# Group zero's projections by pairs of batches, adj row sums in another bank, one v copy on VectorE

**Trace summary.** How to read it: one execution, slowest core, us unless ns; L and a number is a source line. 1 busy time by engine, 2 the same in 40 slices (tenths; PEclk the granted TensorE clock), 3 DMA queues, 4 the chain that set the end, 5 groups by cost and what they waited for, 6 DMA issues and landing times.

```text
span 83.3 us, 1620 instructions; the slowest of 8 cores (81.8 to 83.3 us)
## 1 busy us (share of the span) xinstructions
PE 74.4 (89%) x581; PEld 60.9 (73%) x581; DVE 54.7 (66%) x164; ACT 57.6 (69%) x170; POOL 23.6 (28%) x48
## 2 busy tenths in 40 slices
PE   2999999999979699999999999999999989999700
PEld 1324557866646468799899898999999979999600
DVE  2029983896999986454574766676666644978970
ACT  2502457398999977659599859776977779877710
POOL 5007065995999755410005220000000000000000
PEclk9999999999999999999999999999999999999996
DMA  0899994000000000000000000000000000000042
GB/s 0 163 279 181 279 274 186 8 0 0 0 4 4 8 0 0 0 0 0 0 0 0 0 0 8 0 0 0 0 0 8 0 0 0 0 0 0 20 169 63
DMA packets 1884, 3.44 MB, mean 41 GB/s; under 512 B 339, under 2 KB 1494, under 8 KB 1750
## 3 DMA queue, kind: packets, MB, share of 16 engines
q1 hardware_dynamic: 1590, 3.03, 13.2%
q10 hardware_dynamic: 288, 0.33, 1.7%
HBM read 2.84 MB, written 0.52 MB: 40 GB/s over the span
## 4 chain that ended last, share of the span: by engine, by line
PE 55%; ACT 23%; DVE 11%; DMA 6%; issue 2%; DVEq 0%
PE ps L672 11%; PE ps L740 10%; ACT prob L424 6%; DMA X<-x_in 6%; ACT tanh_c L456 4%; PE ps L752 4%; ACT probT L405 3%; PE ps L604 3%; ACT gate_i L450 3%; PE ps L638 3%; ACT gate_g L450 3%; PE ps L584 2%; PE ps L590 2%; DVE cell L973 2%; DVE ig L963 2%; ACT xn L474 2%
## 5 line engine op out<-in xcount | busy, mean ns | idle before, releaser
L672 PE MATMUL ps<-H,W_lstm 128*128 128x128 f32 (+2 forms) x116 | 18.3, 301 | 0.5 <-DVE H L981 0.4
L672 PEld LDWEIGHTS ps<-H,W_lstm 128*128 128x128 f32 x116 | 15.9, 191 | 1.3 <-DVE H L981 0.9
L740 PE MATMUL ps<-h,W_lstm 128*128 128x128 f32 (+2 forms) x96 | 15.3, 303 | 0.0
L740 PEld LDWEIGHTS ps<-h,W_lstm 128*128 128x128 f32 x96 | 13.5, 191 | 0.3
L456 ACT ACTIVATE tanh_c<-cell 128x256 f32<-128x256 f32 (+2 forms) x22 | 7.9, 360 | 5.8 <-DVE cell L973 3.3
L450 ACT ACTIVATE gate_i<-ps,half_bias 128x256 f32<-128x256 f32 (+2 forms) x22 | 8.9, 406 | 1.7 <-PE ps L740 1.5
L752 PE MATMUL ps<-warm_bf 128*128 128x512 bf16 x23 | 8.2, 510 | 1.6 <-DVE ones L994 1.6
L450 ACT ACTIVATE gate_o<-ps,half_bias 128x256 f32<-128x256 f32 (+2 forms) x22 | 9.3, 424 | 0.0
L450 ACT ACTIVATE gate_g<-ps,bias 128x256 f32<-128x256 f32 (+2 forms) x22 | 9.0, 410 | 0.0
L320 POOL TENSOR_TENSOR rstd<-veps,minus_half 128x2 f32<-128x2 f32 x8 | 5.7, 714 | 7.5 <-DVE veps L855 7.5
L424 ACT ACTIVATE prob<-ps,rmin 128x128 f32<-128x128 f32 x24 | 7.2, 419 | 0.0
(11 more groups left out here) (111 smaller groups left out, 150.8 us busy)
## 6 DMA issues: line engine op xcount, KB each, us to landing
W_lstm<-WihT_in SPq DMA_DIRECT2D x1, 1024.0 KB, 8.4
W_lstm<-WhhT_in SPq DMA_DIRECT2D x1, 768.0 KB, 10.5
out<-prob SPq DMA_DIRECT2D x2, 192.0 KB, 2.0
X<-x_in SPq DMA_DIRECT2D x1, 256.0 KB, 5.7
wqkv<-W_qkv_in ACTq DMA_DIRECT2D x1, 192.0 KB, 5.5
X<-x_in ACTq DMA_DIRECT2D x1, 128.0 KB, 5.0
X<-x_in SPq DMA_DIRECT2D x1, 128.0 KB, 4.8
adj_both<-adj_in SPq DMA_DIRECT2D x1, 128.0 KB, 5.3
```

The costliest lines, as they stand in the source:

```text
L672: l = mm(as_tokens(gate_sums_of(it, gate), it), W_lstm[:, 0, it.p - 1, gate * P:(gate + 1) * P], tokens(it), start=True, stop=it.first)
L740: mm(gate_sums_of(it, gate), W_lstm[:, 1, it.p - 1, gate * P:(gate + 1) * P], before(h2, it), start=False, stop=True).then_inc(gate_sums, 1)
```

**Starting point.**

| | before |
|---|---|
| median of 3 runs | 85.15 us (85.14 to 85.44) |
| profiled execution | 85.2 us, span of the slowest core 83.3 us |
| spans of the 8 cores | 81.8 to 83.3 us |
| granted TensorE clock, by core | 0.986 to 0.995 |
| busy share PE / DVE / ACT / POOL | 89% / 66% / 69% / 28% |
| chain that ended last | PE 55%, ACT 23%, DVE 11%, DMA 6%, issue 2% |

**Task.**

```python
def _L0_gnn_ref(h, W, adj):                 # h: [64, 128, 128], 4 heads of 32
    qkv = (h @ W).reshape(Bn, Nn, 3, H, HEAD_DIM).transpose(2, 0, 3, 1, 4)
    q, k, v = qkv[0], qkv[1], qkv[2]
    mask = jnp.where(adj == 0, -jnp.inf, 0.0)
    scores = jnp.einsum('bhid,bhjd->bhij', q, k) / np.sqrt(HEAD_DIM) + mask
    attn = jax.nn.softmax(scores, axis=-1)
    out = jnp.einsum('bhij,bhjd->bhid', attn, v)
    return out.transpose(0, 2, 1, 3).reshape(Bn, Nn, OUT_DIM)

h = jnp.maximum(_layernorm(x), 0.0)
x = x + _L0_gnn_ref(h, L0_gnn_W, adj)
h = jnp.maximum(_layernorm(x), 0.0)
x = x + _L1_gnn_ref(h, adj, ...)            # two graph convolutions with adj, then LSTMs over windows of 1 to 4 tokens
```

**Change tried.** Group zero is transposed, split and projected by pairs of batches: pair 0 is transposed into bank 4 and pair 1 into bank 7, and a pair's q and k share one bank (5 or 6), read by ScalarE in four pieces of 256 columns. The row sums of adj move from bank 7 to bank 3, ahead of the fourth mask, which waits for their reading. The transposes of group one and v of group zero move behind the scores of group zero. v of group one is copied by VectorE instead of ScalarE, and the transposes of the first probabilities move behind the scores of group one.

```diff
@@ -170,6 +170,7 @@
 
         ps = ctx.enter_context(nc.psum_tensor("ps", [P, 8, BANK], F32))
         PRE_T, PRE_Q, PRE_K, PRE_V = 4, 5, 6, 7
+        PAIR_T, PAIR_QK, SUMS = (PRE_T, PRE_V), (PRE_Q, PRE_K), 3
         V_BANK = (PRE_V, S0[1])
         ON_GPSIMD = ((0, 0), (0, 1), (1, 0))
 
...
@@ -404,17 +406,33 @@
                 act.wait_ge(done, count)
                 a_.activation(to, psum, func).then_inc(ready, 1)
 
-            def read_hT_hi(g):
-                act.wait_ge(xnT_done, g + 1)
-                a_.activation(hT_hi[g][:], ps[:, PRE_T, :], ACT.Relu).then_inc(hT_hi_ready, 1)
-
-            def read_hT(g):
-
-                act.wait_ge(hT_lo_ready, g + 1)
-                a_.activation(hT[g][:], ps[:, PRE_T, :], ACT.Relu).then_inc(hT_ready, 1)
-
-            def read_v(g):
-                read(v_sb[g][:], ps[:, V_BANK[g], :], v_done, g + 1, v_ready)
+            def read_pair_hi(half):
+                act.wait_ge(pair_T_done, half + 1)
+                a_.activation(part(hT_hi[0], half), ps[:, PAIR_T[half], 0:PB * N], ACT.Relu).then_inc(pair_hi_ready, 1)
+
+            def read_pair_hT(half):
+
+                act.wait_ge(pair_lo_ready, half + 1)
+                a_.activation(part(hT[0], half), ps[:, PAIR_T[half], 0:PB * N], ACT.Relu).then_inc(hT_ready, 1)
+
+            def read_pair_qk(half):
+                act.wait_ge(pair_qk_done, half + 1)
+                a_.activation(part(qT[0], half), ps[:, PAIR_QK[half], 0:PB * N], ACT.Copy, scale=-SCALE)\
+                    .then_inc(q_ready, 1)
+                a_.activation(part(kT[0], half), ps[:, PAIR_QK[half], PB * N:2 * PB * N], ACT.Copy)\
+                    .then_inc(k_ready[0], 1)
+
...
             def exp(g, half, bank):
 
...
@@ -489,19 +504,19 @@
             act.wait_ge(wqkv_loaded, 16)
             a_.activation(wqk_hi[:], wqkv[:, 0:2 * D], ACT.Copy).then_inc(wqk_hi_ready, 1)
 
+            read_pair_hi(0)
+            read_pair_hi(1)
             act.wait_ge(sums_done, 1)
-            a_.activation(sums_parts[:], ps[0:ROWS, PRE_V, 0:N], ACT.Copy).then_inc(sums_hi, 1)
-
-            read_hT_hi(0)
-            read_hT(0)
-            read_q(0)
-            read_k()
-            read_v(0)
-            read_hT_hi(1)
-            read_hT(1)
-            read_q(1)
+            a_.activation(sums_parts[:], ps[0:ROWS, SUMS, 0:N], ACT.Copy).then_inc(sums_hi, 1)
+            read_pair_qk(0)
+            read_pair_qk(1)
+            read_pair_hT(0)
+            read_pair_hT(1)
+            read_hT_hi()
+            read_v()
+            read_hT()
+            read_q()
             exp(0, 0, 0)
-            read_v(1)
             exp(0, 0, 1)
             exp_shifted()
             read_probT(0, 0)
@@ -554,32 +569,50 @@
                     l = nc.tensor.transpose(to[:, b * P:(b + 1) * P], src[:, b, :], ident[:])
                 return l
 
-            def norm_T(g):
-
-                if g:
-                    pe.wait_ge(hT_ready, g)
+            def norm_pair_T(half):
+
+                pe.wait_ge(xn_ready, half + 1)
+                for n, b in enumerate(pair(half)):
+                    l = nc.tensor.transpose(ps[:, PAIR_T[half], n * P:(n + 1) * P], xn[0][:, b, :], ident[:])
+                l.then_inc(pair_T_done, 1)
+
+            def norm_T():
+
+                pe.wait_ge(hT_ready, 2)
                 for half in range(2):
-                    pe.wait_ge(xn_ready, 2 * g + half + 1)
+                    pe.wait_ge(xn_ready, half + 3)
                     for b in pair(half):
-                        l = nc.tensor.transpose(ps[:, PRE_T, b * P:(b + 1) * P], xn[g][:, b, :], ident[:])
-                    if g == 0 and half == 0:
-                        warm(2)
+                        l = nc.tensor.transpose(ps[:, PRE_T, b * P:(b + 1) * P], xn[1][:, b, :], ident[:])
                 l.then_inc(xnT_done, 1)
 
-            def project(g):
-
-                pe.wait_ge(hT_hi_ready, g + 1)
+            def project_pair(half):
+
+                both = ((0, slice(0, D)), (PB * N, slice(D, 2 * D)))
+                pe.wait_ge(pair_hi_ready, half + 1)
+                for column, wx in both:
+                    at = ps[:, PAIR_QK[half], column:column + PB * N]
+                    mm(at, wqk_hi[:, wx], part(hT_hi[0], half), start=column == 0, stop=False)
+                    mm(at, wqk_lo[:, wx], part(hT_hi[0], half), start=False, stop=False)
+                pe.wait_ge(pair_lo_ready, half + 1)
+                for column, wx in both:
+                    l = mm(ps[:, PAIR_QK[half], column:column + PB * N], wqk_hi[:, wx], part(hT_lo[0], half),
+                           start=False, stop=column > 0)
+                l.then_inc(pair_qk_done, 1)
+
...
             def value(g):
 
-                pe.wait_ge(hT_ready, g + 1)
+                pe.wait_ge(hT_ready, g + 2)
                 for b in range(GB):
                     l = mm(ps[:, V_BANK[g], b * D:(b + 1) * D], hT[g][:, b * N:(b + 1) * N], wqkv[:, 2 * D:3 * D],
                            start=True, stop=True)
@@ -758,32 +791,36 @@
             warm(9)
             pe.wait_ge(consts, 1)
 
+            norm_pair_T(0)
+            warm(2)
+            norm_pair_T(1)
             pe.wait_ge(adj_loaded, 16)
-            mm(ps[0:ROWS, PRE_V, 0:N], ones[:], adjT, start=True, stop=True).then_inc(sums_done, 1)
-            norm_T(0)
+            mm(ps[0:ROWS, SUMS, 0:N], ones[:], adjT, start=True, stop=True).then_inc(sums_done, 1)
+            pe.wait_ge(wqk_ready, 1)
+            project_pair(0)
+            project_pair(1)
             pe.wait_ge(mask_ready, 1)
-            for bank in range(HEADS):
+            for bank in range(HEADS - 1):
                 put_mask(0, bank)
-            pe.wait_ge(wqk_ready, 1)
-            project(0)
             pe.wait_ge(sums_ready, 1)
+            put_mask(0, HEADS - 1)
+            pe.wait_ge(q_ready, 2)
+            pe.wait_ge(k_ready[0], 2)
+            scores(0)
+            norm_T()
             value(0)
-            norm_T(1)
-            pe.wait_ge(q_ready, 1)
-            pe.wait_ge(k_ready[0], 1)
-            scores(0)
-            project(1)
+            project()
             value(1)
-            pe.wait_ge(q_ready, 2)
+            pe.wait_ge(q_ready, 3)
             put_mask(1, 1)
-            pe.wait_ge(v_ready, 1)
+            pe.wait_ge(v_ready[0], 1)
             put_mask(1, 3)
             pe.wait_ge(k_ready[1], 1)
             put_mask(1, 2)
-            transpose_prob(0, 0, 0)
-            pe.wait_ge(v_ready, 2)
+            pe.wait_ge(v_ready[1], 1)
             put_mask(1, 0)
             scores(1)
+            transpose_prob(0, 0, 0)
             transpose_prob(0, 0, 1)
             transpose_prob(0, 1, 0)
             transpose_prob(0, 1, 1)
@@ -867,10 +904,17 @@
                                          rstd[:, 0, g, b:b + 1], ALU.subtract, ALU.mult)
                 l.then_inc(xn_ready, 1)
 
-            def split_hT(g):
-
-                dve.wait_ge(hT_hi_ready, g + 1)
-                v_.scalar_tensor_tensor(hT_lo[g][:], ps[:, PRE_T, :], 0.0, hT_hi[g][:].bitcast(F32), ALU.max,
+            def split_pair_hT(half):
+
+                dve.wait_ge(pair_hi_ready, half + 1)
+                v_.scalar_tensor_tensor(part(hT_lo[0], half), ps[:, PAIR_T[half], 0:PB * N], 0.0,
+                                        part(hT_hi[0], half).bitcast(F32), ALU.max, ALU.subtract)\
+                    .then_inc(pair_lo_ready, 1)
+
...
             def row_min(g, half):
@@ -886,8 +930,12 @@
                     .then_inc(shifted, 1)
 
             def read_k():
-                dve.wait_ge(k_done, 2)
+                dve.wait_ge(k_done, 1)
                 v_.tensor_copy(kT[1][:], ps[:, PRE_K, :]).then_inc(k_ready[1], 1)
+
+            def read_v():
+                dve.wait_ge(v_done, 2)
+                v_.tensor_copy(v_sb[1][:], ps[:, PRE_T, :]).then_inc(v_ready[1], 1)
 
             def read_probT(g, half):
                 dve.wait_ge(probT_done, 2 * g + half + 1)
@@ -1006,24 +1054,26 @@
             normalize(0, 1)
             dve.wait_ge(adj_loaded, 16)
             v_.tensor_scalar(mask[:], adj_sb, 0.0, MASKED, ALU.is_equal, ALU.mult).then_inc(mask_ready, 1)
+            dve.wait_ge(x_loaded[1], 16)
+            batch_stats(0, 1, 0)
+            split_pair_hT(0)
+            split_pair_hT(1)
+            aggregate(0, 1, 0)
+            add_eps(0, 1, 0)
+            batch_stats(0, 1, 1)
             dve.wait_ge(sums_hi, 1)
             mid = slice(PART, 2 * PART)
-            v_.tensor_tensor(sums_parts[mid, :], ps[mid, PRE_V, 0:N], sums_parts[mid, :].bitcast(F32), ALU.subtract)\
+            v_.tensor_tensor(sums_parts[mid, :], ps[mid, SUMS, 0:N], sums_parts[mid, :].bitcast(F32), ALU.subtract)\
                 .then_inc(sums_ready, 1)
-            dve.wait_ge(x_loaded[1], 16)
-            batch_stats(0, 1, 0)
-            batch_stats(0, 1, 1)
-            aggregate(0, 1, 0)
-            add_eps(0, 1, 0)
-            split_hT(0)
```

(53 more changed lines are left out.)

**Estimate beforehand.** The prediction took the start of group one's exponentials on ScalarE (22.26 us) as the bound: scores ended at 13.5 plus 8.55 us behind them gives 22.05, 0.2 us earlier. Hence 84.95 us, range 84.5 to 85.5.

**After the run.** The kernel needs nearly the same time, 0.36% less.

| | before | after |
|---|---|---|
| median of 10 runs each, run together | 85.35 us (85.14 to 85.47) | 85.02 us (84.69 to 85.34) |
| ratio to before | | 0.9964 (95% interval 0.9948 to 0.998) |
| span of the slowest core in the profiled execution | 83.3 us | 83.2 us |

What follows compares the result with a forecast made beforehand.

Steps and rivals of the forecast that it cites:

- What the time hangs on: Start of group one's exponentials on ScalarE, 22.26 us before; from there ScalarE and TensorE run without slack to the end.
- The scores come 1.7 us earlier: Group zero's scores: half-group reads cost 0.39 us instead of 0.60, so scores end about 13.5 us instead of 15.18.
- Most of it is given back behind the scores: Scores of group zero to exponentials of group one: 8.55 us, 1.5 more than 7.08, leaving exponentials 0.2 us earlier.
- VectorE's row of five operations: Behind group zero's scores: row minimum 1.23, split 0.69, row minimum 1.23, k copy 0.69, v copy 0.69; together 4.5 us.
- Eight transposes instead of four: Behind group one's scores: the first bank's transposes moved there, making two times 0.60 us before the 1.03 us read.
- its own saved v copy does not count: ScalarE ahead of the 1.03 us read: about 0.6 us of new idle time, so saving its v copy gains nothing.
- The way to slower: Fourth mask waits for row sums, or normalized group one is late: scores end near 13.9, 85.5 us; slower chance 0.20.

**Why the prediction was right, and where a step of it missed.**

The main cause, as the traces and the runs show it: the change brings the scores of group zero 1.74 us forward, counted from the landing of x (the head, from the first statistics to the first row minimum, is 9.65 us before and 7.91 after), and the tail, from there to the exponentials of group one, grows by 1.47 us (6.91 to 8.38). From those exponentials on both kernels take the same 61.1 us, so 0.27 us is left, beside the 0.31 us measured (ratio 0.9964). The forecast was 84.95 us and 0.2 us of gain; 85.02 us was measured. That the time is only 0.07 us off owes something to chance: the forecast started from 85.15 us for the kernel before, which took 85.35 in the comparison. The runs with parts of the change, told below, were taken beside 85.56 to 85.58 us for the kernel before, and their differences are against that.

- **What the time hangs on.** The forecast counted back from the start of group one's exponentials and took the rest as without slack. Right: in seven kernels the stretch behind it was 60.8 to 61.1 us, and heads and tails alone put them in the order of their ratios, though two neighbouring pairs of these lie within the noise.
- **The scores come 1.7 us earlier.** Forecast: q and k of both pairs in PSUM by 11.1 us, read by 11.9, scores ended at 13.5. In the trace: 11.24, 11.94 and 13.62, with x 0.17 us later than in the trace before. A ScalarE read of 256 columns took 0.38 us and one of 512 took 0.60, so a half comes sooner, though two of them in a row cost a little more than a whole (0.66 us, 11.28 to 11.94). By the Trainium skill ("ScalarE: Activation LUTs", What ACT_TABLE_LOAD costs) an ACTIVATE with immediate scale and bias takes 186 ns plus 0.833 ns an element. Worked out from that, an estimate is 0.40 us for 256 columns and 0.61 for 512, and the trace agrees. The change also puts the reads of the whole `hT` (the transposed, normalized input) behind those of q and k on ScalarE, where before one of 0.60 us stood ahead of them; what this alone brings is in no run.
- **Two parts that pay only together.** With the new order alone, whole-group q and k, the kernel took 86.47 us (+0.84): TensorE idled 1.04 us for the reads of q and k, which v and the transposes (1.12 and 0.44 us) had covered before. With the pairs alone, in the old order, it took 85.89 us (+0.30): v of group zero waits for a copy of `hT` behind four reads, and stands ahead of the scores. Only with both do the scores end early. The forecast named neither part's own effect.
- **Most of it is given back behind the scores.** Forecast: 8.55 us from the end of the scores to the exponentials instead of 7.08. The chain of waits showed 8.54 (13.62 to 22.16). That the two agree to 0.01 us is in part luck: the last mask, 0.39 us on the chain, was no term of the sum, and the eight transposes took 1.04 us and not 1.20. 1.48 us of the 8.54 are the group one transposes (0.59) and the v products (0.89) that merely changed sides. The Trainium skill ("PSUM — Partial Sum Buffer", Engine vs sequencer instructions) has TensorE's matmuls start and complete in program order; the chain shows these 1.48 us just so, one after the other.
- **VectorE's row of five operations, 4.5 us.** It took 4.48 us (13.68 to 18.16), so the sum was right, but not each part: the first four operations took 3.61 us in a row instead of 3.84, and VectorE then waited 0.18 us for the v products, done at 17.45. TensorE was the later of two nearly equal paths.
- **Eight transposes instead of four.** The sum took the moved transposes at 0.60 us. With them put back ahead of the last mask (ratio 0.9933, not resolved from 0.9964) the tail shrank by 0.14 us only, because the exponentials they need end nearly when the v copy does, so the mask then goes 0.31 us later, and because the four cost only 0.44 us at the end of a row of eight.
- **The step that missed: "its own saved v copy does not count".** The forecast looked at ScalarE's 0.6 us of idle time (0.69 in the trace) and concluded that relieving it is worth nothing. ScalarE's busy time indeed isn't the limit. But the last mask of group one lies in the bank that v is read from, and TensorE waits for that read. By ScalarE it ends 0.31 us later, behind four exponentials; with the copy put back there the kernel was no faster than before (ratio 1.0006). So the copy's place in a queue, not its cost, carries about the whole net gain, in this order: in the kernel before, four transposes stood in that wait and hid the copy. No run has the early scores together with both the copy on ScalarE and those transposes ahead of the mask. The Trainium skill ("PSUM — Partial Sum Buffer", PSUM bank collisions raise a hardware error) asks for semaphores by bank and quadrant. Here the mask would also overwrite v before it is read, so this wait cannot just be dropped; no run here tried it.
- **The way to slower**, row sums or normalized group one coming late, came only in its beginnings: the fourth mask waited 0.19 us for the row sums and ended at 12.12 us, 0.18 after the last read of k. That is hardly later than the reads would have let the scores start, as the hand-off from them took 0.15 us in the kernel with the new order alone. The second pair of group one was normalized at 13.46 us, 0.16 ahead of the end of the scores.

The growth of the tail can be read in full from the two chains, 7.08 us before and 8.54 after, from the end of group zero's scores. The moved work adds 1.48 us. The projections of group one give back 0.15 (1.59 to 1.44). From the end of group one's v products to its scores there were three masks, four transposes and a mask (1.48 us), and there are now the v copy and one mask (1.16), which gives back 0.32. The four transposes more behind the scores add 0.44. Together that is 1.45 of the 1.46 us.

What stays open: the kernel without v of group one, which leaves out its four products and their copy, took 84.52 us, by the ratios 0.95 below the kernel after. Its tail explains 0.57 of it, and another 0.3 lies behind the last computation of the kernel, without a cause that a run shows.

**What to carry to other kernels.**

On an engine that is busy without gaps, moving work from ahead of a milestone to behind it moves the milestone and not the end: find the later instant from which all is unchanged, and sum the stretch up to it. Reads in halves can pay where their wait is exposed, and a new order may be what exposes it, so judge the two together. A copy that frees a PSUM bank is to be weighed by when it ends in its engine's queue, even where that engine has idle time.

**What the runs showed of the hardware that was not expected.**

In the slowest cores of the profiled executions x had landed anywhere from 5.60 to 6.41 us, with the same loads in all kernels, and the spans moved with it (83.3 us before, 83.7 us for the kernel with the first transposes early, which is the faster one). Over all cores it had landed from 3.40 to 6.41 us. Counted from that landing, the head was 7.91 us in all three kernels that share it unchanged, with x at 5.63, 5.77 and 6.41 us. An early x did not make a fast core: in the kernel before, the core where x landed first (3.65 us) had a span of 83.2 us, 0.1 below the slowest, as its 18 warming products, the bf16 products that TensorE runs before its input is there, ended only at 8.45 us; on two other cores of the same execution they ended at 7.06. Differences of 0.3 us are read from stretches between events, after a look at which event came last on that core, not from absolute starts or spans.
